# A Mamba-2 layer with a quantised feed-forward: the next tile's decay exponents move from behind y to behind the input transposes

**Trace summary.** The page is one execution under the profiler, slowest core; times in us unless marked ns, Lnnn a source line. Parts: engine busy times, 40 slices in busy tenths (PEclk is TensorE's granted clock), DMA queues, the critical chain, the costliest instruction groups (busy, mean ns, idle before and its releaser), DMA issues.

```text
span 1729.4 us, 38927 instructions
## 1 busy us (share of the span) xinstructions
PE 1697.2 (98%) x12596; PEld 1392.1 (80%) x12596; DVE 1259.3 (73%) x1894; ACT 843.0 (49%) x1275; POOL 1202.4 (70%) x872
## 2 busy tenths in 40 slices
PE   6999999999999999999999999999999999899998
PEld 5788888888888888888888888888888887688887
DVE  6888648863887289728883788468846887777777
ACT  4666446643664366536652665356634663222221
POOL 4599659964997489757985799569955988423330
PEclk9999999999999999999999999999999999999999
DMA  3322013311231123102220232023202211111101
GB/s 103 100 91 83 24 50 92 87 30 44 79 93 43 31 81 93 55 19 86 83 71 19 74 87 80 19 62 92 87 7 62 87 56 63 50 37 49 49 13 49
DMA packets 71342, 107.23 MB, mean 62 GB/s; under 512 B 16741, under 2 KB 25061, under 8 KB 71305
## 3 DMA queue, kind: packets, MB, share of 16 engines
q1 hardware_dynamic: 70296, 105.38, 20.5%
q10 hardware_dynamic: 1008, 1.38, 0.3%
HBM read 103.51 MB, written 3.15 MB: 62 GB/s over the span
## 4 chain that ended last, share of the span: by engine, by line
PE 95%; DVE 3%; issue 1%; DMA 0%; ACT 0%; POOL 0%; SPq 0%; ACTq 0%; DVEq 0%
PE proj L881 18%; PE proj L883 17%; PE proj L882 17%; PE y L1039 9%; PE y L1012 6%; PE y L1014 6%; PE y L1013 6%; PE y L1026 3%; PE y L881 2%; PE y L883 2%; PE y L882 2%; PE decay L986 1%; PE decay L882 1%; PE decay L883 1%; PE decay L881 1%; PE decay L1161 1%
## 5 line engine op out<-in xcount | busy, mean ns | idle before, releaser
L881 PE MATMUL proj<-xhi,w_hi 128*128 128x512 f32 x1072 | 432.8, 404 | 0.3 <-issue 0.3
L883 PE MATMUL proj<-xhi,w_lo 128*128 128x512 f32 x1072 | 419.7, 392 | 0.0
L882 PE MATMUL proj<-xlo,w_hi 128*128 128x512 f32 x1072 | 418.7, 391 | 0.0
L516 POOL TENSOR_TENSOR g_lo<-gated,g_hi 128x512 fp32r<-128x512 f32 x127 | 162.3, 1280 | 185.5 <-ACT g_hi L758 185.5
L1229 DVE SCALAR_TENSOR_TENSOR v<-proj,par_sb,v 128x510 f32<-128x510 f32 x378 | 275.1, 742 | 20.8 <-DVE v L1229 9.7
L881 PEld LDWEIGHTS proj<-xhi,w_hi 128*128 128x128 f32 x1072 | 201.6, 188 | 57.6 <-issue 14.8
L883 PEld LDWEIGHTS proj<-xhi,w_lo 128*128 128x128 f32 x1072 | 201.5, 188 | 43.9
L882 PEld LDWEIGHTS proj<-xlo,w_hi 128*128 128x128 f32 x1072 | 202.1, 189 | 37.5
L534 POOL TENSOR_TENSOR gated<-hs,gate 128x512 f32 (+1 forms) x126 | 188.6, 1518 | 47.9 <-DVE hs L1364 47.9
L477 POOL TENSOR_TENSOR w_lo<-w_raw,w_hi 128x512 fp32r<-128x512 f32 x144 | 182.4, 1287 | 55.5 <-ACT w_hi L633 55.5
L652 ACT ACTIVATE v<-proj,par_sb 128x512 f32<-128x512 f32 x126 | 98.1, 779 | 237.0 <-PE proj L883 237.0
(11 more groups left out here) (202 smaller groups left out, 3270.3 us busy)
## 6 DMA issues: line engine op xcount, KB each, us to landing
w_raw<-in_win SPq DMA_DIRECT2D x144, 256.0 KB, 2.7
fade_l<-faded SPq DMA_DIRECT2D x128, 256.0 KB, 3.3
wo_raw<-in_wout SPq DMA_DIRECT2D x64, 256.0 KB, 2.6
M<-in_w SPq DMA_DIRECT2D x14, 512.0 KB, 3.8
row_r<-rows SPq DMA_DIRECT2D x256, 3.0 KB
row_l<-rows SPq DMA_DIRECT2D x256, 3.0 KB
cb<-in_w SPq DMA_DIRECT2D x7, 512.0 KB, 3.3
out<-resid SPq DMA_DIRECT2D x8, 256.0 KB, 2.0
```

The source lines that it names most:

```text
L516: e.tensor_tensor(g_lo[:, i % 2, :, :], tokens(t, kk), g_hi[:, i % 2, :, :].bitcast(F32), ALU.subtract)\
L881: e.matmul(o, hi_l, hi_r, start=first, stop=False)
L882: e.matmul(o, hi_l, lo_r, start=False, stop=False)
L883: return e.matmul(o, lo_l, hi_r, start=False, stop=last)
```

**Starting point.**

| what | value |
|---|---|
| time, median of 3 | 1732.67 us |
| the profiled execution | 1731.54 us, its span 1729.4 us |
| TensorE busy | 1697.2 us, 98% |
| VectorE busy | 1259.3 us, 73% |
| GpSimd busy | 1202.4 us, 70% |
| ScalarE busy | 843.0 us, 49% |
| granted clock of TensorE | 0.999 |
| ScalarE at L735 waiting for the exponents (L986) | 27.7 us in all, 56 times |
| 128 KB transfer (`rows` into DRAM), issue to landing, median | 2.2 us |
| the input transposes (L1026) of two steps in a row start at | 617.72 and 632.65 us |
| L1326 of the tile in that first step starts at | 614.56 us and takes 2.34 us |

**Reference program.**

```python
x = x + mamba(layernorm(x))          # x: 4 x 256 x 512; 128 heads of 64, 8 groups, state 128
x = x + ffn(layernorm(x))            # block-quantised 512 -> 1792 -> 512

# mamba, per batch and chunk of 128 tokens
proj = einsum('bsd,ed->bse', x, in_proj_w)            # gate, hs, B, C, dt
hBC  = silu(causal_conv4(hBC));  hs, Bm, Cm = split(hBC)
dt   = clip(softplus(dt + dt_bias), 0, 100)
xch  = hs * dt
A_cum = cumsum(dt * A)                                # inside the chunk
L = exp(_segsum(dt * A))                              # exp(A_cum[l] - A_cum[s]), s <= l: the decay
Y_diag = einsum('bzlhn,bzshn,bhzls,bzshp->bzlhp', Cc, Bc, L, xch)
Y_off  = state of the first chunk, carried to the second
y   = Y_diag + Y_off + hs * D
out = rmsnorm_per_group(y * silu(gate)) * norm_w @ out_proj_w.T
```

**Modification.** In a step of TensorE the call of `exponents` for the next tile stands right behind the transposes, ahead of unit 1, and no longer between y and unit 2. Its matmuls, waits and buffers are the same, and so are the programs of the other engines.

```diff
                 if nxt:
                     unit(0)
                 turn()
+                if ahead:
+                    exponents(g, j + 1, 1 - par_)
                 if nxt:
                     unit(1)
                 else:
                     out_block(g, 0, False)
                 y()
-                if ahead:
-                    exponents(g, j + 1, 1 - par_)
                 if nxt:
                     unit(2)
                     unit(3)
```

**After the run.** The kernel now needs 1.0% more time.

The changed kernel takes 1749.36 us, the median of 4 runs (1748.31 to 1751.03), against 1732.31 us before: a ratio of 1.0103, 95% interval 1.0091 to 1.0115. That is 17 us more. The span of the profiled execution is 1748.9 us against 1729.4 us; that execution is the slowest of the four. TensorE is busy for 1714.7 us against 1697.2 us, so nearly all of the loss is busy time of TensorE and not waiting.

What follows compares the result with a forecast made beforehand. TensorE was taken as the bound. Seams of 0.21 us, less 0.1 to 0.2 us vanishing, net 0 to 0.1 us in 64 steps: 0 to 6 us, likeliest 2 to 3, giving 1735 us, range 1727 to 1747.

Steps and rivals of the forecast that it cites:

- TensorE bounds the step: In the step shown, 14.93 us between input transposes, TensorE waits for no other engine; it makes 95% of the last-ending chain.
- ScalarE's 27.7 us of waiting for the exponents: ScalarE's wait for exponents, claimed off the path because its next tanh waits for VectorE's convolution anyway; counted as nothing.
- VectorE, which has to read the decay before it is overwritten: Before the moved exponents: the previous decay's reader ends some 1.5 us ahead, so that wait should be nothing.
- one more entry into tiles and one more exit: Around moved exponents and y in each step: extra passages between full array and row tiles, 0.09 + 0.12 = 0.21 us.
- two seams that were to vanish: Transposes to projection and y to decay matmuls: seams credited as disappearing, together 0.1 to 0.2 us a step.
- the row load: Load before the exponents, some 0.7 us of margin; if 0.4 us late each step, plus seams, time near 1760 us.
- The entry: Passage from whole-array matmuls into row tiles, sized at 0.09 us from the last projection matmul to y.
- the exit's 0.12 us: First projection matmul comes 0.33 us after the decay matmuls' start, against about 0.21 us of streaming: 0.12 us more.

**Why the prediction was wrong.**

The prediction said 1735 us, 1727 to 1747, with "within 0.2%" (0.43) a little likelier than slower (0.40); the kernel took 1749.36 us against 1732.31 us, 1.0% slower and outside the range.

**The main cause.** The four exponent matmuls, each with 15 rows of weights, run side by side on parts of TensorE's array (their recorded starts lie within 0.01 us, and so do those of y's first two); the transposes and the projection use the array whole. Behind y the exponents had a divided neighbour on one side. Behind the transposes they have the whole array on both sides, so each step enters and leaves a divided array twice in place of once. Measured by starts, the transposes are followed after 0.97 us in place of 0.79 us, unit 1 takes 2.96 us in place of 2.91 us, y is left at the same 2.58 us, and the step is 15.15 us in place of 14.93 us. Over 63 moved places that is 14.2 us of the 17. Counted to the second projection matmul behind, where the records are surer, the exponents cost 0.51 us in their new place and 0.33 us in their old one for the same 0.21 us or so of columns: about 0.3 us of seam in place of about 0.1 us. The remaining 0.04 us lie further on in unit 1.

Four runs show that it is the divided array between whole-array phases. With the semaphore waits taken ahead of the transposes the 0.97 us stayed. With the waits alone behind the transposes it was 0.79 us and the kernel took 1732.83 us. With the exponents between unit 1 and y, next to divided matmuls again, it took 1731.23 us against 1731.58 us before. And with the same exponents made on the whole array behind the transposes, the four added just the 0.86 us of their columns. The Trainium skill says of this, in TensorEngine Tiling (Array Packing), section Key Properties, that "Changing tiling mode (not just tile) drains the TensorE". By that rule the traces agree in where time is lost: 0.10 us on entering from the transposes (0.97 us less the 0.87 us of eight transposes 0.109 us apart) and some 0.2 us behind the exponents, and nothing of either where the array stays whole. What happens in the array meanwhile the runs don't show. Their weight loads behave differently too: the divided exponents' loads start with the matmuls themselves, at 610.40, and the first of the whole-array ones' at 634.09, together with the last transpose. Whether the seam is an emptying of the array or these later loads stays open.

**What held.** TensorE bounds the step and waits for no other engine; ScalarE's 27.7 us of waiting for the exponents was off the path. It fell to 3.2 us in the changed kernel and in the one with the exponents between unit 1 and y, and the latter was not faster by a measurable amount. VectorE, which has to read the decay before it is overwritten, was done in time, but in the first step of a group only just: at 609.93 us, with the exponents at 610.40 us.

**The step that failed.** The prediction counted one more entry into tiles and one more exit, 0.09 + 0.12 = 0.21 us, and then took off 0.1 to 0.2 us for two seams that were to vanish: transposes to projection, and y to exponents. Neither gave that back. From y's start to unit 2 it is 2.58 us, just as it was to the exponents, so that seam was exchanged for another. And between the transposes and the projection there was no seam to save: unit 1's second matmul came 1.11 us after the transposes' start, which is 0.87 us for the eight transposes and 0.23 us for one projection matmul. The net was wrong because vanishing seams were credited without a row that shows two kinds of matmul meeting without them. Undiminished, 0.21 us in 63 places (the prediction took 64) is 13 us, or 1746 us, close to the 0.225 us and 14.2 us measured. That would have lain just inside the range; the last 3 us are the row load in the first step and the single steps below, which stood in no sum. The entry was sized well, at 0.10 us measured. That the exit's 0.12 us fits what is left is in part luck, as it was read up to the recorded start of the first projection matmul: counted to the second one, leaving the exponents for the whole array costs some 0.2 us, and the old place gives back about 0.1 us of it.

**The row load.** The prediction named a late load of the A_cum rows as the way to about 1760 us: 0.7 us of margin in each step, which might be missing. In the steady step it was not: the exponents start 3.6 us after the last issue and wait for nothing. But it was missing once, in the first step, where the load had only just been issued: 1.86 us of waiting, and the kernel with the waits alone behind the transposes has the same 1.9 us in its first step. The prediction read one steady step and did not look at the first.

**The rest.** Of the 19.1 us that the profiled executions differ by, some 3 us lie in single steps and in the windows between groups. One of them is seen in the trace of the changed kernel: unit 0 starts 0.65 us behind the matmul before it, in place of 0.23 us,

```profile
682.25 0.39 PE L883 MATMUL proj<-xhi,w_lo 128*128 128x512 f32 x1
682.90 0.50 PE L881 MATMUL proj<-xhi,w_hi 128*128 128x512 f32 x1 [0.27 <-DVE gate L1250]
```

because VectorE has not freed the bank. In that step one of VectorE's products for hs took 1.65 us, and one step before it took 0.75 us:

```profile
661.71 0.75 DVE L1244 SCALAR_TENSOR_TENSOR hs<-hs,v 128x512 f32<-128x512 f32 x1
...
677.02 1.65 DVE L1244 SCALAR_TENSOR_TENSOR hs<-hs,v 128x512 f32<-128x512 f32 x1
```

In six of the eight groups such a step stands at the fifth tile, before the change too (about 0.15 us there, 0.6 us after). GpSimd worked on a weight piece during both of these products, so that alone doesn't explain the longer one. Why the shift of some 0.5 us in unit 1 and y makes these steps longer was not tried and stays open. It is about a sixth of the loss.

**What to carry to other kernels.**

Order TensorE's phases by how they divide the array: matmuls with few weight rows or few output columns belong next to others that divide it, and a divided group between two whole-array phases cost 0.225 us a step more here than beside a divided neighbour. When a phase is moved, price the old place and the new one as whole sequences, and credit a seam as gone only if some row shows the two neighbours meeting without it. Measure a seam over several matmuls and not to the first one behind it, whose recorded start can lie before the work ahead of it is through (0.79 us here for eight transposes that take 0.87 us). A wait that is off the path (27.7 us of ScalarE's here) is no reason to move anything, and an earlier consumer needs its loads checked in the first step of the loop as well, not only in the steady one.

**What the runs showed of the hardware that was not expected.**

- From y's start to the next phase it takes 2.58 us, whether that is the whole array or the exponents' rows. Most of the price of going back to the whole array is found behind the exponents: unit 1's second matmul starts 0.66 us after them (611.06 - 610.40), where one matmul's 0.21 us of columns and 0.23 us to the next would make 0.44 us.
- Entering divided rows costs about 0.1 us behind the transposes (0.97 us for eight that take 0.87 us) as behind the projection (0.32 us in place of 0.23 us from the last projection matmul, for the exponents and for y alike).
- Four 128-row bf16 matmuls in the middle of fp32 work cost only their columns, 0.86 us for 4 x 512, with no price for the change of type. Divided rows, at 0.55 us a step in the dearest place (0.33 + 0.225), are still the cheaper way for these exponents.
- Three semaphore waits between transposes and the next phase are free when they have ended early enough, 0.79 us with and without them. One that VectorE had fulfilled 0.5 us before the next weight load (604.36 to 604.86) still cost about 0.2 us, in the first step of a group.
